# A graph-attention kernel: a tile's output projection and its residual addition move behind the next step's q projection and q evacuation

## The diff under test

TensorE issues the output projection of a tile one step later, straight behind the q projection of that next step, and no longer at the end of its own step. VectorE issues the addition that makes y behind the evacuation of that step's q, and no longer ahead of the layernorm statistics. GpSimd, ScalarE and the transfers keep their program, and TensorE's loop gets one more step at its end.

```diff
 # TensorE, step_c
                     project(banks[1], hTd[q], 0, cp_q)
+                if real(tau - 3):
+                    t3, q3 = tau - 3, 1 - b
+                    wait(eng, cs_oT, t3 + 1)
+                    wait(eng, cv_y, t3)
+                    for k in range(4):
+                        last = eng.matmul(banks[7][:, :], oT[q3][:, k * C:(k + 1) * C], wo_sb[:, k, :],
+                                          start=(k == 0), stop=(k == 3))
+                    last.then_inc(cp_y, 1)
                 if real(tau - 2):
                     apart(eng, g_const, tau - 1)
...
-                if real(tau - 2):
-                    wait(eng, cs_oT, t2 + 1)
-                    wait(eng, cv_y, t2)
-                    for k in range(4):
-                        last = eng.matmul(banks[7][:, :], oT[b][:, k * C:(k + 1) * C], wo_sb[:, k, :],
-                                          start=(k == 0), stop=(k == 3))
-                    last.then_inc(cp_y, 1)
-            over_tiles(eng, 2, step_c)
+            over_tiles(eng, 3, step_c)
 # VectorE, step_c
                     masks(t, b, dk_f, dk_c, cv_mask)
-                if real(tau - 3):
-                    t, q = tau - 3, 1 - b
-                    wait(eng, cp_y, t + 1)
-                    wait(eng, c_out[q], dma_count(t - 2, q))
-                    wait(eng, cg_y, t + 1)
-                    eng.tensor_tensor(y[q][:, :], banks[7][:, :], xb[q][:, :], ALU.add).then_inc(cv_y, 1)
                 if real(tau):
                     wait(eng, c_xd[b], dma_count(tau, b))
...
                     eng.scalar_tensor_tensor(qs[q], banks[1][:, :], descale[:, 0:1], bq_sb[:, :],
                                              ALU.mult, ALU.add).then_inc(cv_q, 1)
+                if real(tau - 3):
+                    t3, q3 = tau - 3, 1 - b
+                    wait(eng, cp_y, t3 + 1)
+                    wait(eng, c_out[q3], dma_count(t3 - 2, q3))
+                    wait(eng, cg_y, t3 + 1)
+                    eng.tensor_tensor(y[q3][:, :], banks[7][:, :], xb[q3][:, :], ALU.add).then_inc(cv_y, 1)
                 if real(tau - 1):
                     wait(eng, cp_k, t + 1)
```

## The program it belongs to

```python
h = jnp.maximum(_layernorm(x, axis=-1), 0.0)          # x already updated by the first layer
q = (h @ Wq.T + bq).reshape(M, H, Dh)                 # M = 10000, C = 512, H = 8, Dh = 64
kv = (h @ Wkv.T + bkv).reshape(M, H, 2 * Dh)
k, v = kv[..., :Dh], kv[..., Dh:]
a = jnp.einsum('ehc,ehc->eh', q[tgt], k[src]) * scale
ex = jnp.exp(a - segment_max(a, tgt)[tgt])
attn = ex / segment_sum(ex, tgt)[tgt]
o = segment_sum(attn[..., None] * v[src], tgt).reshape(M, C)
x = x + (o @ Wo.T + bo)
```

## The kernel as it stood

| | before |
|---|---|
| median of 3 runs (lowest to highest) | 737.39 us (737.13 to 739.09) |
| the profiled execution: own time, span | 741.21 us, 739.4 us |
| TensorE busy, share of the span | 507.5 us, 69% |
| VectorE busy | 458.2 us, 62% |
| GpSimd busy | 386.2 us, 52% |
| ScalarE busy | 294.6 us, 40% |
| within 500 to 600 us (attention): TensorE, VectorE, GpSimd, ScalarE busy | 98.70, 75.57, 55.66, 47.97 us |
| the same 100 us: granted TensorE clock | 1.00 |

### Profiler output for the unedited kernel

One profiled execution on the slowest core, in us unless ns is written; L12 is line 12 of the kernel. 1 busy time (PEld: TensorE's weight loads), 2 busy tenths in 40 slices (PEclk: granted clock), 3 DMA queues, 4 the chain that ended last, 5 costly groups with the idle time before them and its releaser, 6 DMA issues. The chain is left out here.

```text
span 739.4 us, 9456 instructions
## 1 busy us (share of the span) xinstructions
PE 507.5 (69%) x2180; PEld 284.9 (39%) x2180; DVE 458.2 (62%) x1151; ACT 294.6 (40%) x468; POOL 386.2 (52%) x466
## 2 busy tenths in 40 slices
PE   5896345445665813447634366999999999999972
PEld 2754234333443601223322133544554455455431
DVE  8467456445565764557655454677777787777750
ACT  1744123222222551557951133453544445354410
POOL 2635646665445563554337776554555556555220
PEclk9998557677678775556755689999999999999996
DMA  6565687776989656896752233111112111111000
GB/s 179 180 220 191 196 238 275 178 147 121 256 183 168 188 105 266 229 281 233 224 174 82 68 114 109 45 60 59 58 45 75 44 58 60 59 58 50 30 25 9
DMA packets 47415, 98.76 MB, mean 134 GB/s; under 512 B 20463, under 2 KB 21379, under 8 KB 46606
## 3 DMA queue, kind: packets, MB, share of 16 engines
q1 hardware_dynamic: 31394, 62.05, 29.3%
q0 software_dynamic: 16000, 36.47, 16.4%
HBM read 62.50 MB, written 41.54 MB: 141 GB/s over the span
## 5 line engine op out<-in xcount | busy, mean ns | idle before, releaser
L881 PE MATMUL bank<-WT,hT 128*128 128x512 f16 x480 | 113.3, 387 | 0.0
L939 PE MATMUL bank<-WA,base 128*128 128x512 f32 x160 | 75.7, 617 | 4.4 <-ACT base L703 3.0
L862 PE MATMUL bank<-Pt,mask 128*128 128x512 f32 x40 | 36.6, 1014 | 52.3 <-DVE Pt L1163 19.7
L881 PEld LDWEIGHTS bank<-WT,hT 128*128 128x128 f16 x480 | 46.4, 100 | 50.3 <-issue 3.9
L331 DVE TENSOR_TENSOR base<-base,bo_rot 128x1024 f32<-128x1024 f32 (+1 forms) x28 | 33.2, 1187 | 52.2 <-DMA base<-x_dram 52.2
L479 POOL DMA_INDIRECT xg<-x_dram,idx_all x40 | 46.6, 1165 | 35.3 <-POOL idx_all L494 30.8
L835 PE MATMUL bank<-ident,hd 128*128 128x128 f32 x20 | 8.2, 408 | 70.9 <-DVE hd L1064 70.9
L881 PE MATMUL bank<-WT,M 128*128 128x512 f16 x240 | 56.5, 386 | 0.0
L573 POOL TENSOR_TENSOR WT<-WT,bo_sb 128x512 f32<-128x512 f32 x20 | 25.3, 1263 | 50.6 <-issue 37.5
L331 POOL TENSOR_TENSOR base<-base,bo_rot 128x1024 f32<-128x1024 f32 x12 | 30.8, 2573 | 30.2 <-DMA base<-x_dram 30.2
L939 PEld LDWEIGHTS bank<-WA,base 128*128 128x128 f32 x160 | 29.3, 193 | 40.0 <-issue 29.8
(11 more groups left out here) (251 smaller groups left out, 1441.2 us busy)
## 6 DMA issues: line engine op xcount, KB each, us to landing
base<-x_dram SPq DMA_DIRECT2D x39, 512.0 KB, 5.2
out_dram<-base SPq DMA_DIRECT2D x39, 512.0 KB, 6.0
Pt<-psort_scratch SPq DMA_DIRECT2D x20, 256.0 KB, 3.8
x1c_scratch<-XO SPq DMA_DIRECT2D x20, 256.0 KB, 2.9
XO<-drec_scratch SPq DMA_DIRECT2D x1, 2542.0 KB, 13.2
XO<-skey_scratch SPq DMA_DIRECT2D x1, 1271.0 KB, 13.3
WA<-wq_dram SPq DMA_DIRECT2D x1, 1024.0 KB, 10.0
WA<-wk_dram SPq DMA_DIRECT2D x1, 1024.0 KB, 9.7
```

What stands on the lines that cost most here:

```text
L862: eng.matmul(banks[q][:, :], mask[q][:, :], Pt[q][:, :], start=True, stop=True).then_inc(bp_cum, 1)
L881: last = eng.matmul(bank[:, :], h_parts[:, a, k * C:(k + 1) * C], w_parts[:, w, c, k, :], start=(k == 0 and i == 0), stop=(k == 3 and i == 2))
L939: last = eng.matmul(banks[7][:, :], oT[b][:, k * C:(k + 1) * C], wo_sb[:, k, :], start=(k == 0), stop=(k == 3))
```

## Measured

New time over old: 1.0753, so slower.

| | before | after |
|---|---|---|
| median (lowest to highest), us | 737.7 (737.13 to 739.09) | 792.12 (791.49 to 798.05) |
| ratio after to before, 95% interval | | 1.0753 (1.0699 to 1.0807) |
| span of the profiled execution, us | 739.4 | 789.9 |
| 15 steps, from GpSimd's fourth residual addition to its nineteenth | 472.70 to 688.31: 14.37 us each | 472.06 to 742.17: 18.01 us each |

The change made the kernel 54.4 us slower. A step of the attention went from 14.37 to 18.01 us, and 15 times that difference is 54.5 us.

What follows compares the result with a forecast made beforehand. TensorE was taken to bound the attention at 14.4 us a step; the change closes a ring of 17.9 us, 3.5 us more for 16 tiles, 56 us in all, with the removed wait worth nothing: 793 us, 778 to 812.

Steps and rivals of the forecast that it cites:

- a ring: Attention: y releases GpSimd's addition, then gathers, landing rows, statistics, q and the next y; 3.5 us over today's step; slower 0.92.
- The ring's length: Attention step after the change: 0.15 + 10.83 + 3.4 + 0.1 + 2.05 + 0.7 + 0.7, estimated at 17.9 us.
- addition to gather: GpSimd's own order, from its residual addition to the next gather of xg: 10.83 us.
- gather to the start of the statistics: From GpSimd's gather to VectorE's statistics: rows land 3.4 us later, plus 0.1 us for the wake.
- statistics to the evacuation of q: VectorE, from the statistics on the gathered rows to the q evacuation: 2.05 us.
- The sum: Whole attention: 3.5 us over today's step for the 16 tiles whose gathers wait for a y, 56 us.
- The removed wait: TensorE's output projection waiting for ScalarE's evacuation of oT: at most 4.4 us over 20 tiles, worth nothing once removed.
- Crowding on VectorE: VectorE gets y's 0.69 us between q and k, ahead of the o that TensorE transposes; hidden by the ring.
- The clock: TensorE: a lower granted clock in its new gaps could make the slowdown worse; no size given.
- The other side: GpSimd's idle before its addition is not y's, gathers keep running ahead, 0.22 us a tile remains: 733 us; faster 0.05.

## Looking back

### Why the prediction was right, and where its sizes were off

**The main cause.** The forecast was 793 us, 778 to 812, by a ring that the change closes; measured were 792.12 us, a ratio of 1.0753 (1.0699 to 1.0807). The cause is VectorE's addition y standing behind the layernorm statistics. The statistics wait for gathered rows; GpSimd gathers them only after its own residual addition; that addition waits for a y, since it overwrites a buffer that the y of two tiles before reads. With y ahead of the statistics this is an open chain; with y behind them, the y of one step waits for rows that the y of the step before released. Opening it (four residual buffers in place of two, all else of the change kept, two engines' loops unrolled by four for it) brought the step from 18.01 to 14.53 us, against 14.37 us before the change. With only y moved and the output projection left where it was, the step was 18.01 us too; with only the projection moved, 15.00 us. Doing GpSimd's addition twice lengthened the step by 1.71 us though GpSimd idled about 6 us in each step.

**The ring's length: right.** Summed from the trace of before, it was 17.9 us; one round of after measures 17.91 us, and 15 of them 18.01 us on average (one took 18.92 us: GpSimd idled 1.69 us ahead of its scatter, against 0.89 us in the others, and a little longer ahead of two gathers). Its terms hold singly: addition to gather 10.83 forecast and 10.97 measured, gather to the start of the statistics 3.5 and 3.45, statistics to the evacuation of q 2.05 and 2.01.

**The sum: close in total, by luck in part.** The prediction took 3.5 us for each of 16 rounds, 56 us. It left out one round and the end. From the third addition to the nineteenth, its 16 rounds, the trace shows 455.70 to 688.31 us before and 454.14 to 742.17 us after, 55.4 us more: the first gained only 0.9 us (17.00 to 17.92 us, since it was long before, in the pipeline's start), the other 15 gained 3.64 us each. But the third addition itself already waits for a y behind statistics. It started straight behind its gather before and idles 5.88 us after (first line before, second after):

```profile
455.70 1.27 POOL L573 TENSOR_TENSOR WT<-WT,bo_sb 128x512 f32<-128x512 f32 x1
...
454.14 1.27 POOL L573 TENSOR_TENSOR WT<-WT,bo_sb 128x512 f32<-128x512 f32 x1 [5.88 <-issue]
```

From the second addition to the third this makes 27.64 us in place of 21.69, 5.95 us more, for which the prediction had no term. Nor had it one for the end: behind the nineteenth addition the kernel ends 3.4 us sooner (47.7 against 51.1 us). So from the first addition to its end the profiled kernel is 58.1 us longer (382.45 against 324.37 us). The stretch ahead of the first addition, whose work the change leaves as it was, was 7.6 us shorter in that execution (407.45 against 415.03 us), and the two spans differ by 50.5 us. The medians differ by 54.4 us: as far as the two profiled executions show, the forecast of 56 us came out so near because the missing round, the sooner end and the differing stretch ahead nearly cancel.

**The removed wait: right that it is worth nothing here.** The late output projection no longer waits for ScalarE's copy of its operand. TensorE idled 0.22 us a tile ahead of it, 4.4 us in all; after the change 1.3 us are left. Under the ring TensorE idles anyway (84.28 of 100 us busy, against 98.70 before).

**Crowding on VectorE: hidden by the ring, as forecast, but not free without it.** With the ring opened by four residual buffers, TensorE's weight loads wait 0.46 us a step for the o that y's place between q and k delays, as long as they waited for ScalarE ahead of the output projection before the change (0.47 us). The step is 14.53 us and not below the 14.37 us of before, so no gain of the change is shown even where the ring is gone; the whole times, 749.74 us (737.93 to 751.43) against 746.28 us (741.79 to 749.95), leave open whether there is a small one.

**The clock: a side effect.** The granted clock was 0.94 in 500 to 600 us, against 1.00 before; the prediction named this as what could make it worse. It is a mean: in 617 to 619 us, behind 2.13 us in which TensorE idled, 0.53 was granted, about the lower of its levels (1.2 of 2.4 GHz), and from 619 to 631 us again 1.00. In the next two rounds TensorE idled 2.06 and 2.24 us at the same place, and the clock stayed at 1.00 (633 to 639 and 651 to 655 us). The round from 616.63 to 634.54 us holds this fall and lasted 17.91 us, the rounds on either side of it 18.04 and 18.12 us. The ring doesn't pass through a matmul: y starts 5.71 us after the output projection has ended. So the lower clock shows no cost in the steady rounds.

**The other side: ruled out.** It was that GpSimd's idle time ahead of its addition had another cause than y, for 733 us. The addition starts 0.14 us after y ends in the kernel after, as it started 0.15 us after it in the kernel before, and with y alone put back ahead of the statistics the step fell from 18.01 to 15.00 us.

### What to carry to other kernels

Before an operation is moved later on one engine, follow what it releases on the other engines until the chain comes back to that engine: if it comes back at a point that the operation now stands behind, the chain has become a ring, and its whole length, transfers included, is a lower bound of the step. An engine that idles long before an operation is not slack when that idle time ends with the moved operation; here about 6 us of idle time and a step bound by GpSimd's order stood side by side. If such a move is wanted, open the ring first with deeper buffering of what the released engine overwrites.

### What the runs showed of the hardware

GpSimd's addition and a VectorE multiplication held each other up when they met. VectorE's product of k and q, which reads two tiles from SBUF, took 0.69 us before (14 times, 691 to 726 ns) and 1.26 us after the change (11 times in 500 to 700 us, 1258 to 1266 ns), where GpSimd's addition of two tiles runs at the same time:

```profile
616.63 1.26 POOL L573 TENSOR_TENSOR WT<-WT,bo_sb 128x512 f32<-128x512 f32 x1 [6.01 <-issue]
...
617.18 1.26 DVE L1281 TENSOR_TENSOR qk<-qk 128x512 f32<-128x512 f32 x1
```

With the four buffers the addition falls elsewhere in the step, and the product takes 0.69 us again. The other way round, the second of two additions took 1.71 us while the product ran beside it, against 1.26 us on average in the kernel before, where the two don't meet. The Trainium skill, "GPSIMD Engine Reference", section "Key points", says that GpSimd shares its SBUF interfaces with VectorE and contends with VectorE instructions that have two SBUF inputs; the trace agrees, with 1.26 against 0.69 us. In the change as made the longer product lies outside the ring, and VectorE waits 3.9 us later in each step for gathered rows (42.7 us in 11 steps), so no cost of it is seen in the step.
